# Output projection as three f16 products, with the variance and row transposes placed later

## Chip, cores and metric

The kernel runs on one core of a Trainium2 chip. The metric is the time of one execution in microseconds of the device, as the median of several runs. All times here are microseconds unless ns is written.

## What is computed

A pre-norm block on 16 batches of 256 tokens with 256 features, in float32: attention with a squared kernel instead of a softmax, then a mixture of 64 experts (6 per token) with a shared expert. Cut to what matters:

```
q, k, v = x_n @ Wq.T, x_n @ Wk.T, x_n @ Wv.T          # 16 heads of 16, x_n = layernorm(x)
q, k    = layer_norm(q * gamma + beta), same for k    # per head
attn    = where(causal, (q/4 @ k.T) ** 2, 0)
o       = (attn @ v) / (attn.sum(-1) + eps)
x       = x + o @ Wo.T
x       = x + experts(layernorm(x)) + shared(layernorm(x))
```

## The kernel before

Each of the five engines has its own instruction stream; semaphores join them. A batch goes through the attention as a pipeline of stages: in step n, batch n+1 is normalised, transposed and projected, batch n has its scores and values, batch n-1 its output projection and second layer norm, batch n-2 the shared expert, batch n-3 the expert lists. Steps 4 to 11 are a loop with two steps in its body, the others are written out. After step 14 comes a written-out drain for batches 13 to 15, and then 32 pairs of experts, whose rows GpSimd gathers and adds with indirect DMAs.

On every engine a tuple `ORDER` gives the calls of a step, as (offset of the batch, function), and the drain has tuples of its own. An engine takes them strictly in that order, and a call waits where its semaphore is not there yet. PSUM has eight banks: four for scores, one for values, and three which all the other uses share in turn (`USES`). `bank_free` makes a use wait until the use before it in its bank has been read.

What the text speaks of, with the lines of the profile:
- `split3` (L525 to L527): a product in f16 as three matmuls, high by high, high by low, low by high, into one accumulation. The projections of q, k and v, the shared expert and the gate use it.
- `scores` (L542, L543) in four groups, `values` (L557, L561) in four groups. ScalarE squares the scores (`squares`, L849), GpSimd masks them in `masks` (L1038), and value group g waits for `masked{g}`.
- `output_projection` (L644): four f32 matmuls of 128x256, in the profile as eight rows since an f32 matmul has two of them. Its input `o_nt` is written by ScalarE in `normalised_copy` (L880) from the transposes of `o_n`.
- `variances` (L635) sums the squares of q and k. ScalarE copies the sums (`variance_copy`, L885), `variance_transposes` (L599) turns them, and VectorE reads them in `norms` (L1185), whose result `weigh_v` multiplies onto the values.
- `residual` (L1228), `moments2` (L1235), `variance2` (L1242), `eps2` (L1247) on VectorE, `rsqrt2` (L1051) on GpSimd, `normalise2` (L1254) on VectorE: the second layer norm, after which `x2_transposes` (L570, from `row`) turns its rows. ScalarE casts them to f16 in `x2_high` (L890), VectorE takes the rest in `x2_low` (L1259).
- GpSimd's `ORDER` ends with masks 6, `rsqrt2`, masks 7; VectorE's has residual, norms, moments2, variance2, eps2 one behind the other.
- `compact` (L706), `add_table` (L1361): the expert lists; the first shared-expert product (`shared_up`, "sg") takes the bank that `add_table` frees.

The profile leaves out buffer numbers, so `x2_lo` is x_lo and `st2` is st in its rows.

## Time and profile before

| what | value |
|---|---|
| median of 3 runs | 487.93 (487.63 to 488.63) |
| the profiled execution | 489.08, of it the span 486.8 |
| busy share of the span: TensorE, weight loads, VectorE, ScalarE, GpSimd | 87%, 60%, 70%, 59%, 44% |
| mean granted clock of TensorE | 0.962 |
| up to the first output projection | 0 to 61.4 |
| steps 1 to 13 of the attention | 61.4 to 317.1, 19.7 to 19.9 each in the loop |
| step 14 and drain of the attention and lists | 317.1 to 376.65 |
| expert pairs | 376.65 to 486.8 |

A row of a timeline has the start, the duration, engine and line, the instruction, what is written and what is read, the form and the count. In brackets stands how long the engine was idle before, and what ended that. Matmuls overlap, so what a group of them costs is read from its start to the start of the next group. In a row of stretches each engine has its busy time and number of instructions in the stretch, and then come the granted clock of TensorE, the share of the DMA engines and their rate.

### The profile page before, as it was taken

The page shows a single profiled execution, that of the slowest core. Times are in us where ns is not written, and L with a number is a line of the kernel's source. Part 1 is how long each engine was busy: PE and PEld are TensorE (multiplying, and loading weights), DVE is VectorE, ACT ScalarE, POOL GpSimd, SP SyncE. Part 2 cuts the span into 40 slices and gives each one's busy share as a digit, 9 for nine tenths or more (in the row PEclk, how much of TensorE's full clock was granted, in tenths as well). Part 3 has the DMA queues.
Part 4 walks back from the last instruction along what each step waited for, and adds up shares of the span by engine and source line. Part 5 has one row for each costly group of instructions (what it writes and reads, how often), then busy time and mean ns, then how long its engine had stood idle before and what let it go on. Part 6 is the DMA issues. An engine that isn't in the chain of part 4 may idle for free.

```text
span 486.8 us, 13786 instructions
## 1 busy us (share of the span) xinstructions
PE 421.1 (87%) x4824; PEld 293.8 (60%) x4824; DVE 342.4 (70%) x1187; ACT 287.7 (59%) x712; POOL 212.0 (44%) x267
## 2 busy tenths in 40 slices
PE   0576889999999999999999999878766899999693
PEld 0244557767767677676776766645554476767462
DVE  3735556888887888888888888667786757575360
ACT  0335567668677785787767857776332554655241
POOL 3024234324333344232432434244106778888663
PEclk9979799999999999999999999999995999999797
DMA  6345064483452642525516366483604899963423
GB/s 179 117 137 172 24 201 139 136 268 96 133 174 71 199 124 97 185 96 161 161 59 221 97 203 188 133 275 107 217 29 145 260 299 240 295 138 59 76 20 34
DMA packets 76791, 72.58 MB, mean 149 GB/s; under 512 B 6873, under 2 KB 68297, under 8 KB 76745
## 3 DMA queue, kind: packets, MB, share of 16 engines
q1 hardware_dynamic: 70600, 64.25, 42.1%
q0 software_dynamic: 6144, 7.73, 8.6%
q8 instruction: 27, 0.44, 0.4%
q14 instruction: 20, 0.16, 0.1%
HBM read 47.29 MB, written 26.38 MB: 151 GB/s over the span
## 4 chain that ended last, share of the span: by engine, by line
PE 70%; DVE 15%; issue 5%; DMA 4%; ACT 2%; SPq 1%; POOL 1%; POOLq 0%; DVEq 0%; ACTq 0%
PE bank L525 7%; PE bank L644 6%; PE bank L557 6%; PE bank L527 6%; PE bank L526 6%; PE bank L570 6%; PE bank L794 5%; PE bank L582 4%; PE bank L811 3%; PE bank L825 3%; PE bank L661 3%; PE bank L826 3%; PE bank L542 2%; PE bank L561 2%; PE bank L543 2%
## 5 line engine op out<-in xcount | busy, mean ns | idle before, releaser
L1038 POOL TENSOR_SCALAR_AFFINE_SELECT a_sq<-a_sq 128x512 f32<-128x512 f32 x128 | 81.5, 647 | 178.4 <-ACT a_sq L849 177.7
L849 ACT ACTIVATE a_sq<-bank 128x384 f32<-128x384 f32 x256 | 107.4, 510 | 15.8 <-PE bank L543 15.4
L525 PE MATMUL bank<-x_hi,w_hi 128*128 128x256 f16 x128 | 38.0, 297 | 6.3 <-DVE x_lo L1171 2.8
L557 PE MATMUL bank<-a_sq,v_w 128*32 128x256 f32 x512 | 40.9, 391 | 0.8 <-POOL a_sq L1038 0.7
L526 PE MATMUL bank<-x_hi,w_lo 128*128 128x256 f16 x128 | 37.9, 296 | 0.0
L527 PE MATMUL bank<-x_lo,w_hi 128*128 128x256 f16 x128 | 37.8, 296 | 0.0
L542 PE MATMUL bank<-q_st,k_st 64*128 64x128 f16 x256 | 26.2, 225 | 6.8 <-issue 2.5
L644 PE MATMUL bank<-wo_s,o_nt 128*128 128x256 f32 x128 | 31.9, 392 | 0.0
L1491 DVE SCALAR_TENSOR_TENSOR k_hl<-q_sq,bank 128x96 f32<-128x96 f32 x32 | 8.1, 254 | 32.7 <-ACT q_sq L952 32.5
L543 PE MATMUL bank<-q_st,k_st 64*128 64x256 f16 x256 | 29.4, 276 | 0.0
L644 PEld LDWEIGHTS bank<-wo_s,o_nt 128*128 128x128 f32 x128 | 23.0, 189 | 8.5 <-issue 6.0
L890 ACT CAST x_hi<-bank 128x512 f16<-128x512 f32 x13 | 7.6, 586 | 34.2 <-PE bank L570 34.2
L1046 POOL TENSOR_TENSOR rs<-ve,mhalf 128x2 f32<-128x2 f32 x16 | 11.1, 697 | 37.5 <-DVE ve L1159 37.5
L1177 DVE SCALAR_TENSOR_TENSOR q_hl<-bank,b_c,q_hl 128x512 f16<-128x512 f32 x16 | 12.0, 751 | 20.9 <-ACT q_sq L875 20.9
L561 PE MATMUL bank<-a_sq,v_w 128*32 128x128 f32 x512 | 25.7, 273 | 0.0
L908 ACT ACTIVATE tok_hot<-lo_hot,token 128x512 f16<-128x512 f16 x31 | 21.3, 757 | 6.3 <-DVE lo_hot L1349 6.3
L561 PEld LDWEIGHTS bank<-a_sq,v_w 128*32 128x32 f32 x512 | 16.6, 110 | 11.0
L856 ACT COPY o_t<-bank 128x512 f32<-128x512 f32 x32 | 18.8, 589 | 7.2 <-PE bank L561 7.2
L542 PEld LDWEIGHTS bank<-q_st,k_st 64*128 64x128 f16 x256 | 11.4, 94 | 19.1 <-issue 16.0
L1165 DVE TENSOR_SCALAR xn<-x_all,mv,rs 128x256 f32<-128x256 f32 (+1 forms) x32 | 19.6, 651 | 4.5 <-POOL rs L1046 4.5
L1228 DVE TENSOR_TENSOR x_all<-x_all,bank 128x512 f32<-128x512 f32 (+1 forms) x16 | 11.0, 688 | 16.2 <-PE bank L644 16.1
L582 PE MATMUL bank<-cst,o_t 128*128 128x128 f32 x128 | 21.0, 290 | 1.5 <-DVE x_lo L1171 1.5
(295 smaller groups left out, 1360.7 us busy)
## 6 DMA issues: line engine op xcount, KB each, us to landing
k_stack_d<-k_hl SPq DMA_DIRECT2D x32, 256.0 KB, 2.5
q_st<-q_stack_d SPq DMA_DIRECT2D x32, 256.0 KB, 3.2
k_st<-k_stack_d SPq DMA_DIRECT2D x16, 512.0 KB, 4.5
w_gu<-in_wgu SPq DMA_DIRECT2D x16, 384.0 KB, 5.2
rows_d<-row SPq DMA_DIRECT2D x16, 320.0 KB, 2.6
x_all<-in_wgu SPq DMA_DIRECT2D x12, 384.0 KB, 5.2
x_all<-in_x SPq DMA_DIRECT2D x16, 256.0 KB, 4.5
q_stack_d<-q_hl SPq DMA_DIRECT2D x16, 256.0 KB, 2.1
```

Of the source, the lines that this page charges most:

```text
L525: pe.matmul(o, w[0], xx[0], start=first, stop=False)
L526: pe.matmul(o, w[1], xx[0], start=False, stop=False)
L527: return pe.matmul(o, w[0], xx[1], start=False, stop=last)
L542: pe.matmul(o[:, 0:128], kk[:, 128:256], qq[:, 128:256], start=True, stop=True, tile_position=(q, 0))
L543: mm = pe.matmul(o[:, 128:384], kk[:, 0:128], qq, start=True, stop=True, tile_position=(q, 0))
L557: pe.matmul(O_BANK[32 * j:32 * j + 32, c:c + 256], v_w[p][:, 0, h, :], a_sq[:, h % 8, 128:384], start=True, stop=False, tile_position=(0, ...
L561: mm = pe.matmul(O_BANK[32 * j:32 * j + 32, c + 128:c + 256], v_w[p][:, 1, h, :], a_sq[:, h % 8, 0:128], start=False, stop=True, tile_posi ...
L570: tr = pe.transpose(o[:, 256 * c + 128 * t:256 * c + 128 * t + 128], src[:, t, 128 * c:128 * c + 128], ident)
L582: tr = pe.transpose(home(f"otr{t}", b)[:, 128 * g:128 * g + 128], o_t[:, g, 128 * t:128 * t + 128], ident)
L644: mm = pe.matmul(home("wo", b)[:, 256 * t:256 * t + 256], o_nt[:, c, 128 * t:128 * t + 128], wo_s[:, c, :], start=c == 0, stop=c == 1)
L849: sq = act.activation(a_sq[:, h % 8, :], S_BANK[h % 4][:, 0:384], ACT.Square)
L1038: m = pool.affine_select(out=a, in_=a, pattern=[[0, 2], [0, 2], [1, P]], compare_op=ALU.is_ge, fill=0.0, base=0, channel_multiplier=-1)
```

## The change

The output projection becomes `split3` on f16 halves. ScalarE's `normalised_copy` writes the high half `o_hi` as f16 instead of the f32 copy, a new VectorE step `normalised_low` writes the low half `o_lo`, and the matmuls wait for that one. GpSimd splits the weights once, in `split_out`, ahead of the digit tables and `split_down`; the f32 weights lie in the space of `hi_hot` until then. TensorE waits for the split ahead of step 1. `variance_transposes` moves behind `project_v`, `x2_transposes` behind value group 3, and ScalarE's `x2_high` behind the second out copy. Since `o_nt` is gone, the buffers of the expert sums are listed anew, and six gathers instead of seven may be in flight.

```
-FLIGHT = 7
+FLIGHT = 6
...
+        wo_s = hi_hot[:].rearrange("p t g e -> p (t g e)").bitcast(F32).rearrange("p (c m) -> p c m", c=2)
...
-                        mm = pe.matmul(home("wo", b)[:, 256 * t:256 * t + 256], o_nt[:, c, 128 * t:128 * t + 128],
-                                       wo_s[:, c, :], start=c == 0, stop=c == 1)
+                        tok = slice(128 * t, 128 * t + 128)
+                        mm = split3(home("wo", b)[:, 256 * t:256 * t + 256], (o_hi[:, c, tok], o_lo[:, c, tok]),
+                                    (wo_hi[:, c, :], wo_lo[:, c, :]), c == 0, c == 1)
...
-            pe.wait_ge(sem("s_in"), 16 * 5)
+            pe.wait_ge(sem("setup"), 10)
...
-                act.copy(flat(o_nt[:]), home("ontr", b)[:]).then_inc(sem("ontr_read"), 1)
+                act.copy(flat(o_hi[:]), home("ontr", b)[:]).then_inc(sem("o_hi"), 1)
...
-                     (0, squares, 6), (0, squares, 7), (-1, x2_high), (0, out_copy, 1))
+                     (0, squares, 6), (0, squares, 7), (0, out_copy, 1), (-1, x2_high))
...
-                if k == 10:
+                if k == 8:
                     act.wait_ge(sem("y_out"), 16 * NB)
...
+            def split_out():
+
+                pool.wait_ge(sem("s_in"), 16 * 5)
+                pool.tensor_copy(flat3(wo_hi[:]), flat3(wo_s)).then_inc(sem("setup"), 1)
                 pool.wait_ge(sem("setup"), 9)
-                pool.tensor_tensor(flat3(wd_lo[:]), flat3(wsd_s[:]), flat3(wd_hi[:]), ALU.subtract).then_inc(sem("setup"), 1)
+                pool.tensor_tensor(flat3(wo_lo[:]), flat3(wo_s), flat3(wo_hi[:]), ALU.subtract).then_inc(sem("setup"), 1)
...
+            def normalised_low(b, p):
+                dve.wait_ge(sem("o_hi"), b + 1)
+                dve.tensor_tensor(flat(o_lo[:]), home("ontr", b)[:], flat(o_hi[:]), ALU.subtract).then_inc(sem("ontr_read"), 1)
...
-                    (12, digits), (12, short_digits), (12, gated), (12, one_hots), (13, softmax_sum), (13, weights), (13, top8), (13, keep6),
+                    (12, digits), (12, short_digits), (14, normalised_low), (12, gated), (12, one_hots), (13, softmax_sum), (13, weights), (13, top8), (13, keep6),
```

The places where the order moves, in step 3. First TensorE before, from the variances (q_sq, k_sq) over the output projection (wo_s, o_nt) to the scores:

```order
L635 MATMUL bank<-q_sq,cst 32x256 x2
L635 MATMUL bank<-k_sq,cst 32x256 x2
L644 MATMUL bank<-wo_s,o_nt 128x256 x4
L599 MATMUL bank<-cst,var_t 128x128 x2
L542 MATMUL bank<-q_st,k_st 128x128
```

The variance transposes (var_t) stood between the projection and scores group 3. TensorE after, from the end of the value projection (w_lo, x_hi) to the shared expert (wd_hi, hs_hi):

```order
L530 MATMUL bank<-w_lo,x_hi 128x256
L602 MATMUL bank<-cst,var_t 128x128 x2
L560 MATMUL bank<-a_sq,v_w 32x256 x4
L564 MATMUL bank<-a_sq,v_w 32x128 x4
L528 MATMUL bank<-wd_hi,hs_hi 128x256
```

They have moved past scores group 3 and the value projection, to the front of value group 2. TensorE at the end of the step, before, with the row transposes (row), value group 3 (a_sq, v_w) and the compaction (tok_hot):

```order
L527 MATMUL bank<-wd_lo,hs_hi 128x256
L570 MATMUL bank<-cst,row 128x128 x4
L557 MATMUL bank<-a_sq,v_w 32x256 x4
L561 MATMUL bank<-a_sq,v_w 32x128 x4
L706 MATMUL bank<-tok_hot,hi_hot 64x64 x16
```

And after:

```order
L530 MATMUL bank<-wd_lo,hs_hi 128x256
L560 MATMUL bank<-a_sq,v_w 32x256 x4
L564 MATMUL bank<-a_sq,v_w 32x128 x4
L573 MATMUL bank<-cst,row 128x128 x4
L710 MATMUL bank<-tok_hot,hi_hot 64x64 x16
```

The row transposes and value group 3 have changed places. VectorE before, from the low half of k to the epsilon of the second layer norm (x_all is the residual, qk_var is `norms`, st, mv and ve the layer norm):

```order
L1177 SCALAR_TENSOR_TENSOR k_hl<-bank,b_c,k_hl 128x2x256
L1279 RECIPROCAL grec<-gsum 128x2
L1339 CAST pos_d<-pos_w 128x256
L1349 TENSOR_TENSOR hi_hot<-pos_d,dig_hi 128x1024
L1349 TENSOR_TENSOR lo_hot<-pos_d,dig_lo 128x1024
L1292 TENSOR_SCALAR row<-ex,grec 128x64 x2
L1285 MAX top<-ex 128x8 x2
L1228 TENSOR_TENSOR x_all<-x_all,bank 128x512
L1185 TENSOR_SCALAR qk_var<-bank 128x32 x2
L1235 BN_STATS st<-x_all 128x6 x2
L1242 BN_AGGR mv<-st 128x2 x2
L1247 TENSOR_SCALAR ve<-mv 128x2
```

And after:

```order
L1189 SCALAR_TENSOR_TENSOR k_hl<-bank,b_c,k_hl 128x2x256
L1238 TENSOR_TENSOR o_lo<-bank,o_hi 128x512
L1295 RECIPROCAL grec<-gsum 128x2
L1355 CAST pos_d<-pos_w 128x256
L1365 TENSOR_TENSOR hi_hot<-pos_d,dig_hi 128x1024
L1365 TENSOR_TENSOR lo_hot<-pos_d,dig_lo 128x1024
L1308 TENSOR_SCALAR row<-ex,grec 128x64 x2
L1301 MAX top<-ex 128x8 x2
L1244 TENSOR_TENSOR x_all<-x_all,bank 128x512
L1197 TENSOR_SCALAR qk_var<-bank 128x32 x2
L1251 BN_STATS st<-x_all 128x6 x2
L1258 BN_AGGR mv<-st 128x2 x2
```

The subtraction (o_lo) stands behind the low half of k; `norms` is still ahead of the moments.

## Rows read from the trace of the kernel before

**Rows 1.** Stretches: one step, busy time and instructions per engine, clock.

```profile
218.00:237.90 19.90, 19.59 (x252) 13.79 (x252) 16.41 (x57) 14.61 (x35) 7.30 (x11) 1.00 0.42 135
```

**Rows 2.** Timeline of TensorE, steps 8 and 9.

```profile
204.78 0.63 PE L570 MATMUL bank<-cst,row 128*128 128x128 f32 x4
...
206.50 0.66 PE L570 MATMUL bank<-cst,xn 128*128 128x128 f32 x4
...
207.68 0.27 PE L525 MATMUL bank<-x_hi,s_hi 128*128 128x256 f16 x1
...
217.93 1.99 PE L644 MATMUL bank<-wo_s,o_nt 128*128 128x256 f32 x8
219.85 0.41 PE L599 MATMUL bank<-cst,var_t 128*128 128x128 f32 x2
220.19 0.23 PE L542 MATMUL bank<-q_st,k_st 64*128 64x128 f16 x2
...
220.63 0.28 PE L525 MATMUL bank<-w_hi,x_hi 128*128 128x256 f16 x1
...
222.04 0.64 PE L557 MATMUL bank<-a_sq,v_w 128*32 128x256 f32 x8
...
222.83 0.28 PE L525 MATMUL bank<-wd_hi,hs_hi 128*128 128x256 f16 x1
...
224.47 0.63 PE L570 MATMUL bank<-cst,row 128*128 128x128 f32 x4
```

**Rows 3.** Timeline of VectorE in step 9.

```profile
216.64 0.16 DVE L1279 RECIPROCAL grec<-gsum 128x2 f32<-128x2 f32 x1
...
220.09 0.69 DVE L1228 TENSOR_TENSOR x_all<-x_all,bank 128x512 f32 x1 [0.80 <-PE bank L644]
220.69 0.28 DVE L1185 TENSOR_SCALAR qk_var<-bank 128x32 f32<-128x32 f32 x2
...
222.02 0.46 DVE L1247 TENSOR_SCALAR ve<-mv 128x2 f32<-128x2 f32 x1
...
223.59 0.73 DVE L1254 TENSOR_SCALAR row<-x_all,mv,rs 128x256 f32 x2
...
225.75 0.69 DVE L1259 TENSOR_TENSOR x_lo<-bank,x_hi 128x512 f16<-128x512 f32 x1
226.36 0.41 DVE L1361 TENSOR_TENSOR table<-table,bank 128x256 f32<-128x256 f32 x1
```

**Rows 4.** Timeline of ScalarE in step 9.

```profile
216.40 0.58 ACT L880 COPY o_nt<-bank 128x512 f32<-128x512 f32 x1
...
219.29 0.42 ACT L885 COPY var_t<-bank 128x256 f32<-128x256 f32 x1
```

**Rows 5.** Timeline of TensorE and VectorE in step 0.

```profile
42.02 0.41 PE L599 MATMUL bank<-cst,var_t 128*128 128x128 f32 x2 [1.02 <-ACT var_t L885]
...
42.47 0.29 DVE L1185 TENSOR_SCALAR qk_var<-bank 128x32 f32<-128x32 f32 x2 [2.16 <-PE bank L599]
```

**Rows 6.** Timeline of GpSimd in step 9: two masks, the root between them.

```profile
221.81 0.64 POOL L1038 TENSOR_SCALAR_AFFINE_SELECT a_sq<-a_sq 128x512 f32<-128x512 f32 x1 [1.61 <-ACT a_sq L849]
222.56 0.69 POOL L1051 TENSOR_TENSOR rs<-ve,mhalf 128x2 f32<-128x2 f32 x1
223.21 0.64 POOL L1038 TENSOR_SCALAR_AFFINE_SELECT a_sq<-a_sq 128x512 f32<-128x512 f32 x1
```

**Rows 7.** Timeline of VectorE and ScalarE in the drain, batch 14.

```profile
332.40 0.55 DVE L1264 SCALAR_TENSOR_TENSOR t<-th,bank 128x384 f32<-128x384 f32 x1 [1.01 <-ACT th L895]
...
337.62 0.69 DVE L1228 TENSOR_TENSOR x_all<-x_all,bank 128x512 f32<-128x512 f32 x1 [1.17 <-PE bank L644]
...
333.25 0.59 ACT L880 COPY o_nt<-bank 128x512 f32<-128x512 f32 x1 [0.88 <-PE bank L570]
```

**Rows 8.** Timeline of GpSimd and VectorE in the setup.

```profile
46.72 2.35 POOL L1030 TENSOR_TENSOR wd_lo<-wsd_s,wd_hi 128x768 f16<-128x768 f32 x1
...
47.49 1.66 DVE L1429 CAST tri_b<-cst 128x128 bf16<-128x128 f32 x1
```

More of the change, by code:

```diff
@@ L284, in block_kernel @@
         e_lo = [piece for t in v_w for piece in cut(t, *8 * [H], dt=F16)[4:]] + cut(xn[1], *4 * [H], dt=F16)
-        o_s = cut(o_t, *4 * [H]) + [piece for t in (o_n, o_nt, k_sq, *y) for piece in cut(t, H, H)]
-        o_s += [cut(t, H)[0] for t in (x_hi, x_lo)]
+        o_s = cut(o_t, *4 * [H]) + [piece for t in (o_n, k_sq, *y) for piece in cut(t, H, H)]
+        o_s += [cut(t, H)[0] for t in (o_hi, o_lo, x_hi, x_lo)]
         same = [cut(a_sq, 1024, 896, 768, 640, 512, 384, 256, 128, 1024, 512, dt=F16)]
@@ L715, in _ @@
                      (-1, normalised_transposes), (0, values, 1), (0, scores, 2), (1, variances), (-1, output_projection),
-                     (1, variance_transposes), (0, scores, 3), (1, project_v), (0, values, 2), (-2, shared_down, 0),
-                     (-2, shared_down, 1), (-1, x2_transposes), (0, values, 3), (-3, compact))
+                     (0, scores, 3), (1, project_v), (1, variance_transposes), (0, values, 2), (-2, shared_down, 0),
+                     (-2, shared_down, 1), (0, values, 3), (-1, x2_transposes), (-3, compact))
             LATE_ORDER = [entry for entry in ORDER if entry[1] not in (shared_up, shared_down)]
@@ L1088, in _ @@
             pool.memset(later, 1.0).then_inc(sem("setup"), 1)
-            pool.wait_ge(sem("setup"), 11)
+            pool.wait_ge(sem("setup"), 13)
             pool.tensor_copy(later[:, 0:64], cst[:, C_LATER:C_LATER + 64]).then_inc(sem("later"), 1)
@@ L1365, in _ @@
                      (1, low, "q", q_hl), (-3, add_before), (-2, negative_max), (-3, digits), (1, low, "k", k_hl),
-                     (-2, softmax_sum), (-3, short_digits), (-3, one_hots), (-2, weights), (-2, top8), (-1, residual),
+                     (-1, normalised_low), (-2, softmax_sum), (-3, short_digits), (-3, one_hots), (-2, weights), (-2, top8), (-1, residual),
                      (1, norms), (-1, moments2), (-1, variance2), (-1, eps2), (-2, keep6), (1, invert_norms), (1, weigh_v),
@@ L1437, in _ @@
             in_turn((15, denominators), (15, invert_denominators), (15, divide), (14, x2_low), (13, gated), (13, positions), (13, add_before),
[L1438 removed]
+                    (13, digits), (15, normalised_low), (13, short_digits), (13, hidden_shared), (13, one_hots), (15, residual), (15, moments2), (15, variance2),
                     (15, eps2), (14, negative_max), (15, normalise2), (14, softmax_sum), (14, top8), (14, keep6), (14, mark_chosen), (14, choice),
```

14 lines of the change are left out of this document (9 added, 5 removed).

## The prediction

> **What bounds the kernel now.** I looked first at the stretches by engine: in a steady step of 19.90 us TensorE is busy for 19.59 us at a granted clock of 1.00 (the 2.4 GHz level), VectorE for 16.41 [rows 1]. So in the attention loop an instruction taken off TensorE shortens the step, as long as TensorE does not then wait for something. The timeline of one step, the one whose output projection starts at 217.93, then shows what stands close behind TensorE. Its only visible wait is ahead of the row transposes: twelve f16 products start at 222.83 and need 1.41 (the value projection, the same shape, lasts from 220.63 to 222.04), so they end at 224.24, and the transposes start at 224.47, 0.15 after VectorE's normalised rows end (223.59 + 0.73) [rows 2, 3]. A second one is hidden in the pace: the variance transposes start at 219.85, 0.14 after ScalarE's copy of the variances ends (219.29 + 0.42) [rows 2, 4]. TensorE is thus bound, but with two followers at its heels.
>
> **The f16 projection.** Four f32 products go (eight rows, 217.93 to 219.85: 1.92 us [rows 2]). Twelve f16 products come, which start-to-start are the value projection's 1.41, less up to 0.1, since 1.41 contains the turn to an f32 matmul; I take 1.33, so 219.26. This is 0.59 off TensorE per step. It needs two halves instead of one: ScalarE's cast takes the place of the copy (216.40 + 0.58 = 216.98 [rows 4]), and VectorE adds the subtraction, as long as the one at 225.75 (0.69, the next starts 0.61 later [rows 3]). VectorE, free at 216.64, waits for ScalarE and starts at 217.01; the low half lands at 217.70, ahead of 217.93. So the projection is not late, by 0.1 to 0.2 us, and behind the subtraction VectorE is 0.98 later than before. It had 0.80 idle ahead of the residual at 220.09, thus free at 219.29 [rows 3], and will reach it at about 220.3.
>
> **The variance transposes.** Here the gain goes. The value projection writes to the bank that the variances occupy, so it now waits for the ScalarE copy that the transposes waited for. Scores group 3 (220.19 to 220.63, 0.44 [rows 2]) runs from 219.26 to 219.70; the value projection starts at 219.85. ScalarE's time hangs on the scores ahead of the projection and does not move. If the wait were 0 it would start at 219.70. The transposes follow 1.41 later, at 221.26. VectorE has `norms` between the residual and the second layer norm's moments, in program order; it can start 0.45 after the transposes (42.02 to 42.47, where it waited for them [rows 5]), at 221.71, instead of 220.69. The residual, done at about 220.9, is not what is last. From `norms` to the epsilon addition it is 1.33 (220.69 to 222.02), so 223.04. That addition took 0.46 there, up to GpSimd's mask, which ended at 221.81 + 0.64 = 222.45 [rows 3, 6]. Now that mask is long done; I take 0.17, since the two additions of the same constant at 220.69 took 0.28 together, and keep 0.46 for the range. GpSimd's reciprocal root follows 0.08 later, at 223.29, and 0.65 later the last mask, 0.64 long (222.56, 223.21 [rows 6]), which stands behind the root in program order: 224.58. The last values wait for this mask. TensorE would be there at 221.26 + 0.34 (219.85 to 220.19) + 0.79 (values, 222.04 to 222.83) + 1.41 = 223.80 [rows 2]. **A new wait of 0.78 us** per step, at the last values.
>
> **The row transposes** behind the last values start at 225.37 (224.58 + 0.79); their rows, 1.57 behind the start of the epsilon addition (222.02 to 223.59) less the 0.29 it stood, are done at 225.05 + 0.15, so the 0.23 wait is gone. From the transposes' start to the next step's first transposes are 1.72 (204.78 to 206.50 [rows 2]): row transposes, values and compaction, the same three now in another order. Before they began at 224.47, now at 224.58: **+0.11 per step**. The transposes themselves are later by 0.90, and their readers with them. The shared expert's first product waits for `add_table`, which ends 2.30 behind the transposes' start (224.47 to 226.36 + 0.41 [rows 2, 3]): 227.67, and some 0.1 to reach TensorE, 227.77. TensorE is there 1.18 behind the first transposes (206.50 to 207.68), at 226.30 + 1.18 = 227.48. That is a wait of up to 0.29; none, where the loop's branch falls between. I take 0.19: **+0.30 per step** in all. ScalarE's swap (the out copy ahead of the x2 cast) follows the new order of TensorE and costs nothing by itself, since value group 3 ends as the transposes start.
>
> **Ends.** Steps 1 to 14 have this piece: 14 x 0.30 = 4.2. In the drain VectorE's written order puts the subtraction of batch 14 ahead of `gated`, which started at 332.40. ScalarE's copy, 333.25 + 0.59 = 333.84, holds it back to 333.87 + 0.61 = 334.48, 2.08 later; 1.17 idle ahead of the residual absorbs part [rows 7], so the residual is 0.9 later, and the second layer norm, the last mask and the next batch behind it. For batch 15 the subtraction stands between the digits, at 0 to 0.61; I take 0.3. The projection's own 0.59 is no gain there, since VectorE comes later than the product. Drain: +1.2. In the setup GpSimd splits the output weights ahead of the digit tables and the shared down weights. The like of it, three blocks wide instead of two, took 2.35; a 128x128 cast on VectorE beside it took 1.66 and ended 0.08 behind it [rows 8]. So an added subtraction of 1.57 (2.35 x 512 / 768) can stand before VectorE's setup casts, or not, as it starts while VectorE still weighs step 0's values. I take +0.2, with -0.5 and +1.6 as bounds. The fewer gathers in flight (6 for 7), the earlier wait for the stored rows in the sum copies and the constants of the waits move no work that was last; 0.
>
> By the Trainium skill (SBUF — State Buffer, "Who interferes with whom"), a VectorE instruction in a two-port mode, or with two SBUF inputs against a GpSimd one that reads SBUF, and a GpSimd instruction exclude each other: the second waits the first out. The cast of 1.66 and the 0.46 addition agree with it. By that the added GpSimd subtraction would always be paid by VectorE, and the setup would cost 1.6, the time 1.4 more.
>
> **Sum.** 4.2 + 1.2 + 0.2 = 5.6. The profiled execution took 489.08 (span 486.8, 2.28 around it), so 494.7; the median of the runs, 487.93, is 1.15 below the profiled one, so **493.5**.
>
> **Rivals.** (1) *TensorE stays the bound, and it is faster.* The mechanism is a last mask that is ready when TensorE gets there, at 223.80: each step then gains 0.59 and 0.23, 14 x 0.82 = 11.5, less the 1.4 of the ends: 477.8. For it: TensorE is 98% busy. Against it: the chain from the variance transposes to the mask has durations of the trace in every link, 3.32 against the 2.54 that TensorE has between. It decides by degrees: a chain shorter by 0.40 gives the time before (5.6 / 14), anything more a gain. (2) *No difference*: the value projection finds its bank free (0.15 less), and no wait stands before the shared expert (0.19): 14 x 0.34 = 4.8 less, 488.7. (3) *Worse*: the addition keeps its 0.46, as VectorE, later by a microsecond, meets GpSimd's masks elsewhere: 14 x 0.29 = 4.1 more, 497.6. Its price comes from the trace, where one addition was held so; against it, the masks of scores group 3 come from ScalarE, whose pace does not change. (4) *The setup is paid in full*: the added subtraction of 1.57 stands before VectorE's setup casts as the old one did [rows 8]: 1.4 more, 494.9, within the forecast's own range. Against it: GpSimd starts it while VectorE is not yet at its casts. It is what the page's rule above would make of the setup. That the change does not do what it says is only possible in the order: the rows of the changed program show it.
>
> **Chances.** Forecast (490.5 to 496.5) 0.52; rival 4 0.08; rival 3 0.13; rival 2 0.12, of which 0.10 within 0.2% (487.0 to 488.9; a measurement of this kernel tells about 0.2% from no change) and 0.02 above; rival 1 and all in between that is faster 0.15. So faster 0.15, same 0.10, slower 0.75. The range for 8 in 10 reaches down over rival 2 to 486.0, which leaves out some 0.12 of the fast cases, and up to 498.5, rival 3 with the setup's share.
>
> **What the changed profile would show.** Right: twelve f16 rows in 1.3 to 1.4 us for the projection; TensorE idle 0.7 to 0.9 ahead of the last values, released by GpSimd's mask, in every step; VectorE idle 0.6 to 1.0 ahead of `norms`, released by the variance transposes; no wait ahead of the row transposes; steps of 20.0 to 20.2 us. Wrong: steps under 19.6 us, the last values without a wait, or the projection waiting for its low half, which would make the step longer by another way than this one.

## The result, and the profile after

The changed kernel takes 495.58 (median of 4 runs, 494.57 to 495.92), the kernel before 488.28 in the runs beside it: a ratio of 1.0127, with an interval of 1.0097 to 1.0157. It is slower, by 1.3%. The profiled execution took 495.44, of it the span 493.7, 6.9 more than before. The starts of the 16 output projections in both traces tell where these lie:

| stretch | before | after | more |
|---|---|---|---|
| up to the first projection (setup) | 61.41 | 61.90 | 0.49 |
| steps 1 and 2 | 18.90, 19.02 | 19.64, 19.70 | 1.42 |
| steps 3 to 11, nine (mean of one) | 19.76 | 19.94 | 1.61 |
| steps 12 and 13 | 20.51, 19.35 | 20.52, 19.36 | 0.02 |
| step 14 | 18.52 | 19.28 | 0.76 |
| batch 14's projection to batch 15's | 11.61 | 13.53 | 1.92 |
| from there to the end | 139.61 | 140.29 | 0.68 |

One steady step as a stretch (the answer to [rows 1]; the columns are the same):

```profile
200.92:220.87 19.95, 19.18 (x259) 13.60 (x255) 17.23 (x58) 14.72 (x35) 7.52 (x11) 1.00 0.43 135
```

TensorE is busy 0.41 less than before, but it now stands for 0.77 (0.31 before), and VectorE has 0.82 more to do. The timeline of TensorE in that step, which answers to [rows 2]:

```profile
200.92 0.28 PE L528 MATMUL bank<-wo_hi,o_hi 128*128 128x256 f16 x1
...
202.34 0.23 PE L545 MATMUL bank<-q_st,k_st 64*128 64x128 f16 x2
...
202.78 0.28 PE L528 MATMUL bank<-w_hi,x_hi 128*128 128x256 f16 x1
...
204.10 0.38 PE L602 MATMUL bank<-cst,var_t 128*128 128x128 f32 x2
...
207.44 0.64 PE L560 MATMUL bank<-a_sq,v_w 128*32 128x256 f32 x8 [0.76 <-POOL a_sq L1049]
...
208.23 0.65 PE L573 MATMUL bank<-cst,row 128*128 128x128 f32 x4
...
209.19 0.66 PE L573 MATMUL bank<-cst,xn 128*128 128x128 f32 x4
...
210.62 0.28 PE L528 MATMUL bank<-x_hi,s_hi 128*128 128x256 f16 x1
```

The projection lasts 1.42 (200.92 to 202.34), and the last values wait 0.76 for GpSimd's mask. VectorE and GpSimd in the same step, which answer to [rows 3, 6]:

```profile
200.00 0.69 DVE L1238 TENSOR_TENSOR o_lo<-bank,o_hi 128x512 f16<-128x512 f32 x1 [0.29 <-ACT o_hi L884]
...
200.99 0.69 DVE L1365 TENSOR_TENSOR hi_hot<-pos_d,dig_hi 128x1024 f16<-128x1024 int16 x1
201.60 1.12 DVE L1365 TENSOR_TENSOR lo_hot<-pos_d,dig_lo 128x1024 f16<-128x1024 int16 x1
...
203.61 0.67 DVE L1244 TENSOR_TENSOR x_all<-x_all,bank 128x512 f32 x1
204.52 0.29 DVE L1197 TENSOR_SCALAR qk_var<-bank 128x32 f32<-128x32 f32 x2 [0.25 <-PE bank L602]
...
205.85 0.17 DVE L1263 TENSOR_SCALAR ve<-mv 128x2 f32<-128x2 f32 x1
...
210.15 0.41 DVE L1377 TENSOR_TENSOR table<-table,bank 128x256 f32<-128x256 f32 x1
...
201.31 0.87 POOL L1049 TENSOR_SCALAR_AFFINE_SELECT a_sq<-a_sq 128x512 f32<-128x512 f32 x1 [3.86 <-ACT a_sq L853]
...
206.11 0.69 POOL L1062 TENSOR_TENSOR rs<-ve,mhalf 128x2 f32<-128x2 f32 x1 [0.42 <-DVE ve L1263]
206.75 0.64 POOL L1049 TENSOR_SCALAR_AFFINE_SELECT a_sq<-a_sq 128x512 f32<-128x512 f32 x1
```

VectorE reaches the residual without a gap; ahead of `norms` it stands 0.25 only. The lower one-hots took 0.69 before and now 1.12: the subtraction has pushed them into GpSimd's mask. `add_table` ends at 210.56, and the shared expert's first product starts 0.06 behind it: that is a second place at which TensorE follows VectorE. In step 1, where VectorE has less to do, the same places look otherwise (VectorE, then TensorE):

```profile
65.49 0.29 DVE L1197 TENSOR_SCALAR qk_var<-bank 128x32 f32<-128x32 f32 x2 [1.39 <-PE bank L602]
...
68.36 0.64 PE L560 MATMUL bank<-a_sq,v_w 128*32 128x256 f32 x8 [2.11 <-POOL a_sq L1049]
```

So two things are late, `norms` behind the moved transposes and the residual behind VectorE's added work, and which of them sets the mask had to be tried.

### The profile page after: what moved, and what is told of

The parts are those of the page before. It is cut to its first block and busy times, and to the rows that moved or that the text cites. A ratio compares the mean times of both kernels' runs of the same rounds, so it can differ in the third digit from the quotient of the medians.

```text
span 493.7 us, 13932 instructions
## 1 busy us (share of the span) xinstructions
PE 415.9 (84%) x4888; PEld 290.6 (59%) x4888; DVE 352.9 (71%) x1203; ACT 288.3 (58%) x712; POOL 213.8 (43%) x269
## 5 line engine op out<-in xcount | busy, mean ns | idle before, releaser
L1049 POOL TENSOR_SCALAR_AFFINE_SELECT a_sq<-a_sq 128x512 f32<-128x512 f32 x128 | 83.7, 664 | 166.8 <-ACT a_sq L853 166.0
L560 PEld LDWEIGHTS bank<-a_sq,v_w 128*32 128x32 f32 x512 | 10.2, 108 | 24.7 <-POOL a_sq L1049 18.6
L564 PEld LDWEIGHTS bank<-a_sq,v_w 128*32 128x32 f32 x512 | 16.7, 111 | 11.0
L573 PE MATMUL bank<-cst,xn 128*128 128x128 f32 x64 | 10.8, 293 | 11.9 <-DMA cst<-in_const 10.5
L528 PE MATMUL bank<-wd_hi,hs_hi 128*128 128x256 f16 x60 | 17.0, 284 | 4.2 <-DVE hs_lo L1399 2.9
L528 PEld LDWEIGHTS bank<-x_hi,w_hi 128*128 128x128 f16 x128 | 13.4, 104 | 12.1 <-DVE w_lo L1418 4.9
```

The source lines that it names most:

```text
L528: pe.matmul(o, w[0], xx[0], start=first, stop=False)
L560: pe.matmul(O_BANK[32 * j:32 * j + 32, c:c + 256], v_w[p][:, 0, h, :], a_sq[:, h % 8, 128:384], start=True, stop=False, tile_position=(0, ...
L564: mm = pe.matmul(O_BANK[32 * j:32 * j + 32, c + 128:c + 256], v_w[p][:, 1, h, :], a_sq[:, h % 8, 0:128], start=False, stop=True, tile_posi ...
L1049: m = pool.affine_select(out=a, in_=a, pattern=[[0, 2], [0, 2], [1, P]], compare_op=ALU.is_ge, fill=0.0, base=0, channel_multiplier=-1)
```

## Experiments

Theory V: the new place of the variance transposes delays `norms`, in VectorE's order the moments and the epsilon addition behind it, in GpSimd's order the root and the last mask behind that. Theory L: VectorE comes late to the residual, because the subtraction and the lengthened one-hots stand ahead of it. Times in one table; the kernel before had 488.6 to 489.65 in these rounds, and the runs of one kernel were up to 9 apart, so the steps of the traces tell more than the medians. A step is the mean of steps 4 to 11.

| kernel | time | ratio to before (interval) | step | batches 14 to 15 |
|---|---|---|---|---|
| before | | | 19.77 | 11.61 |
| changed | 495.58 | 1.0127 (1.0097 to 1.0157) | 19.95 | 13.53 |
| vtr_back | 489.33 | 0.9999 (0.9963 to 1.0035) | 19.75 | 13.53 |
| norms_late | 490.00 | 1.0002 (0.9971 to 1.0032) | 19.64 | 13.53 |
| mask_first | 496.73 | 1.0105 (1.0052 to 1.0159) | 20.11 | 13.54 |
| f32_moves | 499.55 | 1.0210 (1.0126 to 1.0294) | 20.47 | 11.61 |
| f16_only | 491.51 | 1.0042 (1.0004 to 1.0079) | 20.01 | 13.54 |
| loop_fixed | 498.47 | 1.0150 (1.0105 to 1.0195) | 20.41 | 13.53 |
| loop_fixed2 | 491.98 | 1.0068 (1.0029 to 1.0108) | 19.88 | 13.53 |
| loop_fixed3 | 489.83 | 1.0029 (1.0002 to 1.0055) | 19.69 | 13.54 |
| f32_fixed3 | 493.68 | 1.0098 (1.0066 to 1.0130) | 20.20 | 11.61 |
| drain | 496.03 | 1.0095 (1.0054 to 1.0136) | 19.95 | 11.77 |
| best3 | 489.26 | 0.9988 (0.9958 to 1.0018) | 19.70 | 11.77 |
| light_vector | 482.71 | 0.9870 (0.9823 to 0.9916) | 19.33 | 11.77 |

### Cutting the chain, one link each

vtr_back, TensorE's order:

```
-(0, scores, 3), (1, project_v), (1, variance_transposes), (0, values, 2),
+(1, variance_transposes), (0, scores, 3), (1, project_v), (0, values, 2),
```

> Of the change only the place of the variance transposes is undone: they stand ahead of scores group 3 again, behind the f16 output projection. Theory V (the place of the variance transposes delays `norms`, and through it the mask and the last values): the 0.25 idle ahead of `norms` in a steady step goes, in steps 1 and 2 the 1.39; TensorE now stands for ScalarE's copy of the variances instead, 0.35 to 0.5 ahead of the transposes, so that a steady step gains only 0.1 to 0.2 and the early ones 0.9 or more; the wait ahead of the last values falls from 0.7 to under 0.2. Time 490 to 493. Theory L (VectorE comes to the residual late, because the subtraction of 0.69 and the lower one-hots, 1.12 for 0.69, stand ahead of it, and it is this that delays the mask): the mask ends only 0.25 earlier; a steady step as long as in the changed kernel, the early steps too, time 494 to 496.

norms_late, VectorE's order:

```
-(1, norms), (-1, moments2), (-1, variance2), (-1, eps2), (-2, keep6),
+(-1, moments2), (-1, variance2), (-1, eps2), (1, norms), (-2, keep6),
```

> On VectorE `norms` goes behind the epsilon addition of the second layer norm (it stood ahead of the moments); nothing else differs from the changed kernel, TensorE's order is the same. The chain from the variance transposes to the mask is thus cut, while all of VectorE's work stays. Theory V (the wait for the transposes delays the mask): the wait ahead of the last values goes in every step, 0.7 or more each, time 483 to 486. Theory L (the late residual delays it): in a steady step the mask comes earlier by the 0.25 idle and the 0.28 of `norms` itself, so that 0.2 to 0.3 of the wait of 0.76 stays; rows end 0.25 earlier, since behind them VectorE's queue is the same; the early steps, where the idle time was 1.39, gain 0.7 to 1.4 each. Time 488 to 491.

mask_first, GpSimd's order:

```
-(0, masks, 6), (-1, rsqrt2), (0, masks, 7))
+(0, masks, 6), (0, masks, 7), (-1, rsqrt2))
```

> On GpSimd the last mask goes ahead of the reciprocal root of the second layer norm (it stood behind); nothing else differs from the changed kernel. Whatever delays the epsilon addition, the last mask no longer waits for it: TensorE's wait ahead of the last values goes (0.76 to under 0.1). By the chain of the trace the mask then ends at 206.3 in the step whose output projection starts at 200.92, the root 0.65 later, at 206.94, the rows some 0.7 behind it or as now at 207.9, and the row transposes can start at 208.0 to 208.2, where TensorE is by 207.47: the wait moves behind the last values, 0.5 to 0.7 ahead of the row transposes, released by VectorE's rows, and the step gains 0 to 0.2. Time 492 to 496. If the order of GpSimd alone were the cause, nothing would wait in its place: 0.7 a step, time 484 to 486.

TensorE in a steady step of vtr_back, of norms_late and of mask_first, one row each, and then the last mask in the first two:

```profile
197.88 0.41 PE L602 MATMUL bank<-cst,var_t 128*128 128x128 f32 x2 [0.43 <-ACT var_t L889]
```

```profile
203.94 0.64 PE L560 MATMUL bank<-a_sq,v_w 128*32 128x256 f32 x8 [0.35 <-POOL a_sq L1049]
```

```profile
209.86 0.63 PE L573 MATMUL bank<-cst,row 128*128 128x128 f32 x4 [0.99 <-DVE row L1270]
```

```profile
201.47 0.64 POOL L1049 TENSOR_SCALAR_AFFINE_SELECT a_sq<-a_sq 128x512 f32<-128x512 f32 x1
```

```profile
203.25 0.64 POOL L1049 TENSOR_SCALAR_AFFINE_SELECT a_sq<-a_sq 128x512 f32<-128x512 f32 x1
```

In the steady step vtr_back came out as V gave it: the wait at the last values is gone, TensorE gives 0.43 to ScalarE's copy instead, and the step is 0.20 shorter. The early steps did not: steps 1 and 2 gained 0.79 and 0.14 (18.85 and 19.56), where V gave 0.9 or more each, and the time, 489.33, lies just under the 490 to 493. norms_late came out as L gave it: with the chain from the transposes cut, 0.35 of the wait of 0.76 stays (0.2 to 0.3 expected). The two fit together. Behind the projection's start the last mask ends at 6.47 in the changed kernel, at 6.15 in vtr_back (start at 195.96), at 6.17 in norms_late (start at 197.72) and at 5.92 in the kernel before: in a steady step the moved transposes are 0.3 of the wait, VectorE's lateness the rest, some 0.4, and vtr_back hides that rest since its TensorE comes 0.55 later to the last values. norms_late also takes `norms` itself out of the mask's way, so it isn't L alone. Steps 1 and 2 fall from 19.64 and 19.70 to 18.69 and 19.02 in norms_late, to what they were before: there the chain through `norms` is the whole loss. In mask_first the wait only moves to the row transposes, and is 0.99 where I gave 0.5 to 0.7, since the masks now meet the epsilon addition, which takes 0.62 for 0.17; the step is 0.16 longer where I gave 0 to 0.2 shorter, and the time, 496.73, is above the 492 to 496.

### Each half of the change alone

f32_moves is the kernel before with the three moves of the order (the lines of the diff above); f16_only is the changed kernel with these three moves undone.

> The kernel before, with its f32 output projection, and only the order of the change: the variance transposes behind the value projection, the row transposes behind the last values, and ScalarE's swap that goes with it. No subtraction on VectorE, no split in the setup. Theory V (the order alone delays the mask): with VectorE as light as before, it is free for `norms` at 220.7 of the step that starts at 217.93, but the transposes start at 221.7 and are ready 0.45 later, at 222.15, where VectorE is idle for 1.3; the epsilon addition comes at 223.5, the last mask ends at 225.0, TensorE would be at the last values at 224.24: a wait of 0.8, a step of 20.3 to 20.5 instead of 19.80, time 7 to 10 us above before. Theory L (the subtraction and the longer one-hots delay it): the wait stays under 0.3 and the time within 3 us of before.

> The changed kernel with all three moves of the order undone: f16 output projection, variance transposes ahead of scores group 3, row transposes ahead of the last values. By theory L VectorE comes to the residual as late as in the changed kernel (0.5 later behind the projection's start than before), so the rows end some 6.7 behind the projection's start where it was 6.4, and TensorE, which has won 0.6 in the projection, gives 0.43 back at the variance transposes and stands 0.3 to 0.6 ahead of the row transposes: steps of 19.8 to 20.2, time 489 to 494. Were the order of the change alone the loss, f16 without it would gain 0.4 to 0.8 a step: 477 to 483.

f32_moves in a steady step, VectorE and TensorE:

```profile
222.65 0.69 DVE L1349 TENSOR_TENSOR lo_hot<-pos_d,dig_lo 128x1024 f16<-128x1024 int16 x1
...
227.05 0.29 DVE L1185 TENSOR_SCALAR qk_var<-bank 128x32 f32<-128x32 f32 x2 [1.26 <-PE bank L599]
...
229.98 0.64 PE L557 MATMUL bank<-a_sq,v_w 128*32 128x256 f32 x8 [0.76 <-POOL a_sq L1038]
```

f16_only, TensorE and VectorE:

```profile
197.89 0.41 PE L602 MATMUL bank<-cst,var_t 128*128 128x128 f32 x2 [0.43 <-ACT var_t L889]
...
202.76 0.63 PE L573 MATMUL bank<-cst,row 128*128 128x128 f32 x4 [0.39 <-DVE row L1270]
...
196.66 1.12 DVE L1365 TENSOR_TENSOR lo_hot<-pos_d,dig_lo 128x1024 f16<-128x1024 int16 x1
```

Steps and times came out as expected. The moves alone cost 0.70 a step: VectorE stands 1.26 for the transposes, and the one-hots take 0.69. This is V without VectorE's added work, but all three moves stand in it together. The f16 product alone costs 0.24: what TensorE wins in the projection it gives back whole at the variance transposes (they start 1.91 behind the projection's start at 195.98, and 1.92 before [rows 2]), the one-hots take 1.12 without any move, and the row transposes start 6.78 behind the projection's start instead of 6.54; this is L without the moves. Together they cost 0.18, less than either. Part of the reason can be read from the runs: vtr_back has the f16 product and two of the moves, f16_only the f16 product alone, and their steps are 19.75 and 20.01, so the exchange of the row transposes and the last values, with ScalarE's copies, wins 0.26 in the f16 kernel, and the place of the variance transposes loses 0.20 (19.95 against 19.75). That the f16 product makes the chain of V earlier by its 0.50, and that part of VectorE's lateness lies beside the wait for the transposes, fits the traces but was not tried by itself.

### Which of VectorE's followers comes next

Three orders on top of the changed kernel, each mending the wait that the one ahead of it showed. All have the root ahead of mask 6 on GpSimd, and on VectorE the epsilon addition ahead of the expert weights and the top 8:

```
 loop_fixed   residual, moments2, variance2, eps2, weights, top8, normalise2, norms, keep6, invert_norms, weigh_v
 loop_fixed2  residual, moments2, variance2, eps2, norms, weights, top8, normalise2, keep6, invert_norms, weigh_v
 loop_fixed3  residual, moments2, variance2, eps2, norms, invert_norms, weigh_v, normalise2, weights, top8, keep6
```

> The changed kernel with VectorE's and GpSimd's order fitted to it: VectorE does the residual, the moments and the epsilon addition ahead of the expert weights and the top 8, the normalised rows behind these, and only then `norms` and the weighing of the values; GpSimd does the reciprocal root ahead of mask 6. TensorE's order, and the drain, are untouched. By theory L the residual starts where the projection ends (202.5 for 203.6 in the step that starts at 200.92), the epsilon addition at 204.4, the root at 204.6, masks 6 and 7 end by 206.5, rows by 206.2: no wait ahead of the last values or the row transposes, and TensorE is the bound again. Steady steps of 19.1 to 19.3 (19.95 in the changed kernel, 19.77 before), the early ones shorter too: 14 times 0.7 is 9.8, time 484 to 487, below the kernel before. If instead the f16 products themselves, or VectorE's and GpSimd's shared port, cost what was lost, the steps stay above 19.6 and the time above 491.

> As the kernel in which VectorE does the residual, the moments and the epsilon addition ahead of the expert weights and the top 8, and GpSimd the root ahead of mask 6, with one thing mended: `norms` stands right behind the epsilon addition, ahead of the weights, the top 8 and the normalised rows. In the run before it stood behind the normalised rows, and TensorE stood 1.10 us a step in the middle of the shared expert's second product, whose second half writes to the bank that `norms` empties. By the theory that VectorE's late residual and its queue set the last mask, that wait goes and nothing takes its place but up to 0.15 at the last mask: 20.40 less 1.10 is 19.30, so steps of 19.3 to 19.45, against 19.95 in the changed kernel and 19.80 before. Over 14 steps 7 to 9 us under the changed kernel, so 486 to 489 where the changed one is at 495.6. If the steps stay at 19.6, as with `norms` late alone, the residual is not what is late.

> As the kernel before it in this row (VectorE does residual, moments and epsilon addition first, then `norms`; GpSimd the root ahead of mask 6), with the second follower mended too: the weighing of the values comes next, ahead of the normalised rows, and the expert weights and the top 8 go behind the rows. In the run before, TensorE stood 0.50 us a step ahead of the row transposes, released by VectorE's weighing of the values, whose bank the transposes take over. By the theory that whatever VectorE and GpSimd do between the one-hots and the row transposes is the one chain that bounds the step, the weighing is now done 5.1 behind the projection's start, the masks 5.8, the rows 5.7 to 6.4, and TensorE gets to the row transposes at 6.6: no wait over 0.2 is left, steps of 19.2 to 19.4 (19.95 in the changed kernel, 19.80 before). Time 482 to 486 where the kernel before has 489.6. If the f16 product brought nothing by itself, the steps would stay at 19.6 to 19.8.

TensorE's wait in a steady step of the first, the second and the third, and for the third VectorE's run and TensorE behind it:

```profile
210.68 0.28 PE L528 MATMUL bank<-wd_hi,hs_hi 128*128 128x256 f16 x1 [1.10 <-DVE qk_var L1197]
```

```profile
204.94 0.66 PE L573 MATMUL bank<-cst,row 128*128 128x128 f32 x4 [0.50 <-DVE v_w L1212]
```

```profile
204.46 0.44 PE L710 MATMUL bank<-tok_hot,hi_hot 128*64 128x64 f16 x16 [0.35 <-DVE y L1332]
...
206.38 0.28 PE L528 MATMUL bank<-x_hi,s_hi 128*128 128x256 f16 x1
...
195.93 0.69 DVE L1238 TENSOR_TENSOR o_lo<-bank,o_hi 128x512 f16<-128x512 f32 x1 [0.29 <-ACT o_hi L884]
...
205.92 0.41 DVE L1377 TENSOR_TENSOR table<-table,bank 128x256 f32<-128x256 f32 x1
```

All three missed: 20.41, 19.88 and 19.69 a step where I gave up to 19.3, 19.45 and 19.4. In the steady step the wait at the last mask was gone each time, as L says (steps 1 and 14 keep 1.15 to 1.26), but another took its place, each through one of the three shared banks: the shared expert's second half waits until `norms` has emptied its bank, the row transposes until the values are weighed, the compaction until the shared expert's sums are taken. I had called the mask the bound; the bound is VectorE's run from the subtraction to `add_table`. In loop_fixed3 it goes from 195.93 to 206.33 with no gap over 0.15, 10.40 in all, and an order mostly chooses at which of its results TensorE stands.

The wait that the profile names isn't the one that sets the step. Call the time from the start of the subtraction to the end of `add_table` the run. In a steady step of each of these f16 kernels with the moved row transposes the shared expert's first product, which takes the bank that `add_table` frees, starts 0.05 or 0.06 behind the end of `add_table`. The next projection starts 10.25 behind that product, and the next subtraction 0.92 ahead of the projection, so the step is the run and 9.39 (10.25 and 0.06 less 0.92) to within 0.02, whatever waits stand inside it:

| kernel | VectorE's run | step |
|---|---|---|
| loop_fixed | 11.00 | 20.40 |
| mask_first, every other step | 10.76 | 20.15 |
| changed | 10.56 | 19.95 |
| loop_fixed2 | 10.48 | 19.88 |
| loop_fixed3, every other step | 10.40 | 19.79 |
| vtr_back | 10.36 | 19.75 |
| norms_late | 10.25 | 19.65 |
| loop_fixed3, the steps between | 10.20 | 19.59 |

In the changed kernel the run holds 0.25 and 0.35 in which VectorE itself waits, in vtr_back 0.47, in norms_late and in loop_fixed3 none. So the whole wait of 0.76 at the mask was never there to be won: with the mask in time, in loop_fixed2, vtr_back and loop_fixed3, the step is 0.07 to 0.26 shorter. The sum does not hold in f16_only, where TensorE stands at the row transposes and the product starts 0.60 behind `add_table`, nor in the kernel before.

f32_fixed3 is the kernel before with VectorE's and GpSimd's order of loop_fixed3.

> The kernel before, with its f32 projection and TensorE's order, and only VectorE's and GpSimd's order of the mended loop. It tells what of the mended kernel's gain is the order and what the f16 product. VectorE cannot start the residual before the projection ends (it stood 0.80 for it), so the rows come only 0.3 to 0.4 earlier, as the weights and the top 8 no longer matter there; the wait of 0.23 ahead of the row transposes goes, TensorE is busy for the rest: steps of 19.5 to 19.7, time 1 to 4 below before, 486 to 488.5. If it comes to 484 or less, the f16 product is worth nothing and all is the order.

It missed as well: 20.20 a step instead of 19.5 to 19.7. VectorE stands 1.78 ahead of the residual, which starts where the f32 product ends, the rows then meet the masks and take 1.06 instead of 0.73, and TensorE stands 0.43 for them. loop_fixed3 is 0.5 a step shorter with this order, but it has the f16 product and TensorE's moves besides; how much of the 0.5 is the product was not tried.

### The drain

```
-(14, normalised_low), (12, gated), (12, one_hots),
+(12, gated), (12, one_hots), (14, normalised_low),
...
-(13, digits), (15, normalised_low),
+(15, normalised_low), (13, digits),
```

> The changed kernel with only the drain's written order on VectorE altered: the subtraction of batch 14 behind the gating and the one-hots of batch 12 instead of ahead of them, that of batch 15 ahead of the digits instead of behind. The loop is untouched. If the drain's loss (13.53 between the last two output projections, 11.61 before) is VectorE standing 2.48 for ScalarE's cast of batch 14, the residual of batch 14 comes 1.5 to 2.1 earlier, the waits ahead of the values and of the shared expert's product (0.33, 1.25, 0.81) shrink to under 0.8 together, the distance falls to 11.8 to 12.3, and the last projection no longer stands 0.64 for its low half. Time 1.3 to 2 below the changed kernel, 493.5 to 494.3 where that is at 495.6. If the distance stays above 13, the drain's loss is of another cause.

> The kernel with the loop mended in both places, and the drain's order too (the subtraction of batch 14 behind the gating and the one-hots of batch 12, that of batch 15 ahead of the digits). The distance of the last two output projections was 13.53 in the changed kernel and 11.77 with this order alone. If the two edits add, it is 1.3 to 1.8 below the kernel with the loop alone: 480.5 to 484.5. If the lower granted clock that follows in the drain takes it back, the two are the same.

The drain of the changed kernel, VectorE and TensorE (answering to [rows 7]):

```profile
338.15 0.69 DVE L1238 TENSOR_TENSOR o_lo<-bank,o_hi 128x512 f16<-128x512 f32 x1 [2.48 <-ACT o_hi L884]
...
343.13 0.68 DVE L1244 TENSOR_TENSOR x_all<-x_all,bank 128x512 f32<-128x512 f32 x1
...
342.13 0.64 PE L560 MATMUL bank<-a_sq,v_w 128*32 128x256 f32 x8 [0.33 <-POOL a_sq L1049]
...
344.24 0.27 PE L528 MATMUL bank<-wd_hi,hs_hi 128*128 128x256 f16 x1 [1.25 <-POOL hs_lo L1068]
...
346.52 0.64 PE L560 MATMUL bank<-a_sq,v_w 128*32 128x256 f32 x8 [0.81 <-POOL a_sq L1049]
...
353.41 0.27 PE L528 MATMUL bank<-wo_hi,o_hi 128*128 128x256 f16 x1 [0.64 <-DVE o_lo L1238]
```

The new order takes the distance from 13.53 to 11.77 in every kernel that has it, so the cause is shown: VectorE's order there let `gated` and all behind it stand for ScalarE's cast. The two subtractions were moved together, and what each is worth was not tried. Of the 0.64 at the last projection 0.37 stays, where I gave none, and behind that projection TensorE waits 1.81 at the compaction for 1.41, so 0.40 comes back there. That the whole execution gets shorter is not shown: 496.03 and 489.26 miss the 493.5 to 494.3 and the 480.5 to 484.5 that I gave, the second with the loop's own miss; the medians of drain and of the changed kernel, and of best3 and loop_fixed3, are within the spread of their runs. In best3's trace step 13 took 20.60 at a granted clock of 0.92, in loop_fixed3's 18.99 at 1.00, with the same wait of 1.11 ahead in both.

### Less work on VectorE

```
+def weights_early(b, p):          # on GpSimd, behind mask 7
+    for t in range(2):
+        gw = pool.tensor_scalar(row[p][:, t, H:ROW], ex[:, t, 0:64], grec[:, t:t + 1], 0.5, ALU.mult, ALU.mult)
+    gw.then_inc(sem("row"), 1)
...
+VectorE: ..., weigh_v, normalise2, top8, add_shared, keep6, mark_chosen, choice
```

> The mended loop and the mended drain, and less work in VectorE's run: the expert weights (0.41 to 0.78 a step on VectorE) are computed by GpSimd behind the last mask, and the shared expert's sums go ahead of the marking of the chosen experts, since TensorE stood 0.35 for them ahead of the compaction. The theory after eleven runs: from the subtraction to the token table VectorE works without a gap, 10.4 us a step, and each order only chooses which of the waits behind it TensorE meets; only work taken off VectorE there shortens the step. By it the mean step falls from 19.69 by about the weights' 0.33 to 0.43, to 19.25 to 19.4, the shared sums end 7.2 behind the projection's start, the table at 9.0, and TensorE waits under 0.15 at either. Time 4 to 6 under the mended loop, 483 to 486. If the chain is not VectorE's, the steps stay at 19.6 to 19.8 and the time at 488 to 490.

The step as a stretch, and VectorE, TensorE and GpSimd in it:

```profile
195.93:215.25 19.32, 19.18 (x260) 13.59 (x256) 16.91 (x56) 14.79 (x35) 8.14 (x13) 1.00 0.43 139
```

```profile
195.01 0.69 DVE L1243 TENSOR_TENSOR o_lo<-bank,o_hi 128x512 f16<-128x512 f32 x1 [0.29 <-ACT o_hi L884]
...
204.52 0.41 DVE L1382 TENSOR_TENSOR table<-table,bank 128x256 f32<-128x256 f32 x1
...
204.99 0.28 PE L528 MATMUL bank<-x_hi,s_hi 128*128 128x256 f16 x1
...
201.68 0.67 POOL L1066 TENSOR_SCALAR row<-ex,grec 128x64 f32<-128x64 f32 x2
```

As expected: a step of 19.33. The run is 9.92 long (195.01 to 204.93) instead of 10.40, TensorE is busy for 19.18 of 19.32, and the time is 1.3% under before and just under the 483 to 486 that I gave: the first kernel here that beats both. Three things were changed at once: the expert weights, the place of the shared sums, and the drain's order. The wait of 0.35 at the compaction went with the sums, and that is nearly the gain of the step, so the order alone is a rival. The traces decide against it: the product behind `add_table` again starts 0.06 behind its end, and the step is again the run and 9.39 (9.93 and 9.39 are 19.32), so the step fell because `add_table` ends earlier. The weights that went to GpSimd are 0.33 of the 0.48 (203.00 to 203.33 in loop_fixed3); the rest is not put down to one instruction. That VectorE's run sets the step is thus shown by taking work off it, not only by moving it. TensorE is not yet the bound: the product comes 1.50 behind the transposes of xn, which need 1.18, where I gave waits under 0.15.

How much of the gain is the f16 product's was not tried, since no f32 kernel had this lighter list for VectorE. An estimate: the shorter of the two steps before, 19.68, less the 0.23 that TensorE stood in it, is 19.45, so the product, or what its moves allow, is worth 0.1 at the least.

## Why the prediction was right, point by point

- **Direction and size.** Forecast 493.5, slower; measured 495.58, inside the range. The sum gave 5.6 on the span, the traces 6.9: setup 0.49 for 0.2, steps 1 to 14 3.81 for 4.2, drain and what follows 2.60 for 1.2. That the steps come close to 4.2 is partly luck: steps 1 and 2 cost 1.42 for 0.60, steps 3 to 11 1.61 for 2.7, steps 12 and 13 0.02 for 0.6, and step 14 0.76 for 0.3. The steady step of 19.95 is just under the 20.0 to 20.2 that I gave as the sign.
- **The projection** came to 1.42, not 1.33: of the value projection's 1.41 up to the f32 values I took off 0.08 for the turn to an f32 matmul. The value projection now takes 1.32 up to f32 transposes (202.78 to 204.10), and the output projection 1.42 up to f16 scores. So the 0.09 does not go with a turn to f32, as I had it; it stands where the tile form changes (`128*128` to `128*32` before, `128*128` to `64*128` now), and no run tells more. TensorE gains 0.50. The low half was ready at 200.69, 0.2 ahead of the product, as computed.
- **The wait of 0.78 at the last values** is 0.76, with both of its ends earlier by nearly the same: behind the projection's start the mask ends at 6.47, where I had 6.65, and TensorE is at the last values at 5.76, where I had 5.87. The value projection started 1.86 behind it, without the wait of 0.15 that I gave, and took 1.32, so the transposes came at 3.18 and `norms` at 3.60, where I had 3.33 and 3.78. The residual starts at 2.69, where I had 2.37: I had not seen that the subtraction pushes the one-hots into the mask (1.12 for 0.69). So VectorE stood 0.25 ahead of `norms`, not the 0.6 to 1.0 that I gave as the sign of the mechanism, except in steps 1 and 2 (1.39 each). In the sum the late residual changes little, since `norms` is still last; but of "the residual is not what is last" only 0.25 is left in the steady step, and norms_late shows that 0.35 of the wait stays when the transposes no longer matter.
- **The price per step**, 0.30, was 0.18 in the loop. The 0.30 was 0.11 for the wait at the mask less what TensorE gains, and 0.19 for a wait at the shared expert. The first came to 0.01 (the transposes of xn start 8.27 behind the projection, 8.26 before). The second came to 0.25: the shared expert's first product stands 1.43 behind the transposes instead of 1.18, for `add_table`. That makes 0.27 against a step before of 19.68; but before, every second step paid 0.23 for the loop's branch ("issue"), which the new wait covers. I named the branch and did not count it. Steps 12 and 13, written out, paid nothing, and had waits of their own before; steps 1 and 2 paid 0.74 and 0.68.
- **The drain** was the mis-sized term: 1.92 up to the last projection, for 1.2. I saw the 2.08 that `gated` loses and let 1.17 idle absorb it; but the shared expert's hidden rows behind `gated` are awaited by TensorE too (1.25), ahead of the residual's own effect, and the projection of batch 15 waits 0.64 for its low half, where I had 0.3. The drain experiment shows the term: with VectorE's order mended the distance is 11.77.
- **Lower clock.** In step 14 the last values wait 2.11, and behind that the row transposes take 1.12 instead of 0.63, the 1.2 GHz level for a while. The step as a stretch in the changed kernel, and in norms_late, where the wait is 1.62:

```profile
320.60:339.88 19.28, 15.38 (x212) 10.34 (x208) 12.59 (x44) 11.45 (x29) 7.08 (x12) 0.91 0.73 218
```

```profile
315.21:332.85 17.64, 13.95 (x211) 9.55 (x208) 12.82 (x44) 11.44 (x29) 7.02 (x12) 1.00 0.80 238
```

The same matmuls keep TensorE busy 1.43 longer at the mean of 0.91, but norms_late also has 0.49 less to wait. A closer pair is step 1 of the changed kernel and of drain, which is the same code with the same wait of 2.11 at the last values:

```profile
61.90:81.54 19.64, 16.91 (x227) 12.00 (x223) 12.36 (x37) 13.44 (x33) 7.26 (x11) 1.00 0.48 144
```

```profile
62.00:82.49 20.49, 18.38 (x226) 12.93 (x223) 12.46 (x37) 13.46 (x33) 7.26 (x11) 0.92 0.45 138
```

The lower clock costs 0.85 there. f32_moves has the 2.11 in step 14 too, with the clock at 1.00, and takes 18.64, near the 18.52 before: so the clock can be most of the 0.76 that this step lost, and I had no term for it. Of the 0.68 behind the last projection at most 0.46 is the same effect (the transposes of batch 15, last section); that stretch took 140.03 to 143.20 in kernels with the same code there, so the 0.68 can't be resolved.
- **Setup.** Rival 4 fell: VectorE's last setup cast ends at 49.27 and did at 49.41 before. GpSimd's added subtraction took 1.15 and met the cast `s_hi` (1.10 for 0.62), but `tri_b` then met nothing and took 0.26 for 1.66 [rows 8]. By the rule of the Trainium skill (SBUF — State Buffer, "Who interferes with whom") the two exclude each other, and the lengthened cast agrees; that this must be paid once more does not follow from it. What the forecast had no term for is TensorE itself, which stands 0.90 in the setup for GpSimd's split of the output weights:

```profile
46.78 0.66 PE L573 MATMUL bank<-cst,xn 128*128 128x128 f32 x4 [0.90 <-POOL wo_lo L1041]
```

From the variances of the setup to these transposes it is 5.58 before, 4.65 in f32_moves and 5.63 in the changed kernel, so the split takes back what the moves win there. Whether any of it reaches the first projection is not shown. The 0.49 itself can't be resolved: the first projection started between 58.16 and 63.21 in kernels with the same setup.
- **Rivals.** Rival 2 had two conditions: the first held (the value projection found its bank free), the second did not (0.25 at the shared expert). Rival 3 had its mechanism half right: VectorE, later by a microsecond, did meet the masks elsewhere, at the one-hots and not at the epsilon addition. Rival 1, TensorE as the bound, needed a mask that is ready in time. loop_fixed2 and loop_fixed3 have one, and are no faster than before, because VectorE's run then holds TensorE elsewhere; that second follower I had not seen.
- **Not tried:** the smaller number of gathers in flight, and the sum copies' earlier wait; what they cost in the expert part is within what the kernels with the same code there differ by (the stretch behind the last projection, above).

## What to carry to other kernels

Work taken off a full engine is paid for by the neighbour that prepares its operands: add up that neighbour's unbroken run (here 10.4 of 19.7 in loop_fixed3, with 0.80 idle in it before the change) ahead of trusting the gain, and find which of its results the full engine takes last. A wait named by the profile can be only the first follower; where banks are shared, each that is removed can uncover the next, and a test that takes work away tells the chain from its symptoms. In a written-out order, put an instruction that waits for another engine behind those that are ready: the drain got 1.76 back up to the last projection by moving two instructions, and lost 0.40 of it behind.

## What the runs showed of the hardware

- A VectorE comparison of 128x1024 int16 with two inputs in SBUF and a GpSimd mask of 128x512 f32 lengthen each other: 1.12 for 0.69 and 0.87 for 0.64, in every steady step. The mask began at 201.31, inside the upper one-hots, and took 0.23 longer; the lower one-hots began at 201.60, inside the mask, and took 0.43 longer. In direction that is as the Trainium skill (SBUF — State Buffer, "Who interferes with whom") has it for two SBUF inputs; that one stands until the other is done, these durations do not show. VectorE's rows of 128x256 beside two masks took 1.24 for 0.73 (loop_fixed), the epsilon addition 0.62 for 0.17 (mask_first).
- After waits of like length TensorE's clock fell in one run and not in another: step 1 above at 1.00 and at 0.92 behind the same 2.11, and the row transposes of batch 15 took 1.09 behind a wait of 1.62, and 0.63 behind a wait of 1.77 in the kernel before:

```profile
358.71 1.09 PE L573 MATMUL bank<-cst,row 128*128 128x128 f32 x4 [1.62 <-DVE row L1270]
```

```profile
352.88 0.63 PE L570 MATMUL bank<-cst,row 128*128 128x128 f32 x4 [1.77 <-DVE row L1254]
```

- Two multiplications of 128x64 f32 by a number per row took GpSimd 0.67 together, VectorE 0.41 alone and 0.78 beside a mask. Here GpSimd had room for it: it was busy for 8.14 of the step of 19.32.
